# Idle identity products on TensorE, a scaling moved from VectorE to ScalarE, and new order tables in a fused token, state-space and expert kernel

## Chip, cores and metric

The kernel runs on one core of one Trainium2 chip. The metric is device microseconds (us) of one execution; the median of several runs is shown. TensorE (PE in the rows) multiplies matrices, VectorE (DVE) and ScalarE (ACT) work element by element, GpSimd (POOL) does the same more slowly, SyncE (SP) issues DMAs.

## What is computed

Eight independent items go through three layers. Per item (256 image tokens and 128 text tokens, 256 features):

```python
ek = exp(k);  num = exp(w_bias*mask) @ (ek*v);  den = exp(w_bias*mask) @ ek
h = layernorm((sigmoid(q) * num / den) @ out_w + out_b + x)      # 256 tokens
h = concat([h, txt])                                             # 384 tokens
# state-space layer on layernorm(h): widen to 512 channels, 4-tap conv, silu,
# delta = softplus(dt @ W_dt + b_dt), then for 16 states s, along the tokens:
state = state * exp(delta * A[s]) + delta * u * B[s];  y += state * C[s]
h = h + layernorm(x2 + ((y + u*D) * silu(z)) @ W_out)
# experts, two loops, on z = layernorm(h):
for _ in range(2):
    zn = rmsnorm(z);  combine = top-2 groups, top-1 expert in each
    z = z + sum over 8 experts e of combine[e] * (silu(zn @ w1[e]) @ w2[e])
out = h + z
```

## The kernel before

Every engine walks through a list of steps that was written out by hand, in the tables `START` and `PERIOD`. A step has a name and an index (`up.3.1`, `cast.4`), and a suffix: a plus is an item later, a minus an item earlier than the period. `order(engine)` turns START once and PERIOD for each further period into a sequence of (step, index, item); the engine runs the step's branch of one long `if`. Semaphores alone keep the engines right, so a step at the head of an engine's list that has to wait holds up all that stands behind it.

The steps of one item, in the order of the data:

- Token layer: `project` (four parts on TensorE; each part's bank comes free by `tok_kv` on VectorE, L814), `tok_exp`, `mix`, `tok_y`, `turn_mixed`, `ytt`, `mix_out` (L479, L482), `tok_stats`, `tok_norm`, `tok_x2`.
- State-space layer: `turn_x2` (L491), `widen_x`, `tap` and `conv`, `u`, `dbc`, `dt`, `bc`, `delta`, `abs`, `xb`, `ex` (L687), `ope`, `ln` (L691), `del` (L910, L913). Then 16 times: `cast` (TensorE spreads a row of B), `db` (VectorE, L926), `decay` (ScalarE, four exponentials, L712), `scan` (VectorE, L939), `c_times` and `sum` (GpSimd, L1129, L1138; the first item adds up in PSUM by `y_add` on TensorE instead). At the end `widen_z` and `sz` make the gate, `finish` applies it (L951), `mamba_out` projects (L556, L558).
- Experts: `out_stats`, `out_norm`, `zn`, `turn_z` (L569), `high`, `low`, `logits`, `shift`, `lg_exp`, `weigh`, and per loop eight experts: `up` (12 products per half, HP has two banks), `silu` (ScalarE, L738), `down`, `add` (VectorE, L1058). Values of even experts are split in two halves of 16 bits, `hi` (ScalarE, L747), `h_scale` (VectorE, L1011) and `low_h` (GpSimd, L1168), and `down` needs both. Between the loops stand `square`, `pow_z`, `zn.1`, `turn_z.1`, `logits.1`: the turn.

The experts of one item stand between the state-space steps of the next. The first item also splits the experts' weights: `w1_max`, `w2_max` (VectorE, L1063, L1069), `w1_split`, `w2_split` (ScalarE), `w1_low`, `w2_low` (GpSimd), each behind a load that SP issues in its own list (`w1_load`, `w1_again`, `w2_load`, `w2_again`); `w2_plain` loads the blocks that stay unsplit. A helper records most products, so they have one line, L440, and are told apart by their tiles: MP, HP and YP are banks of PSUM.

Lines that say how an engine waits (`silu` and `h_scale`):

```python
if fb % 2 == 0 and NX * i + n:
    act.wait_ge(low_made, NX * i + n - 2 + fb // 2 + 1)
a.activation(to, HP[:, fb % 2, 0:T], ACT.Silu, scale=UNSCALE[:, 0:1]).then_inc(silued, 1)

dve.wait_ge(hi_made, NX * i + n + half + 1)
v.tensor_scalar(HF[:, own, :], HF[:, own, :], HSCALE[:, 0:1], None, ALU.mult).then_inc(h_scaled, 1)
```

Of the kernel before, what the change touches and what calls it, by code (L numbers as in the profile page):

```python
# [13 lines left out]
P = 128  # L14
# [61 lines left out]
        tok_exp.0+ decay.7 w1_split.7 w2_split.0 tok_exp.1+ decay.8 tok_exp.2+ w2_split.2 decay.9 tok_exp.3+
        decay.10 decay.11 w2_split.4 w2_split.6 ytt+ decay.12 decay.13 decay.14 x2t.0+ x2t.1+ decay.15 tap.0+
        tap.1+ tap.2+ u.0+ tap.3+ u.1+ u.2+ u.3+ dt+ abs.0+ abs.1+ abs.2+ abs.3+ high.0 ex+ lg_exp.0 silu.0.0
        silu.0.1 ln+ hi.0.0 silu.0.2 silu.0.3 hi.0.1 silu.1.0 silu.1.1 y_init+ silu.1.2 silu.1.3 silu.2.0
        silu.2.1 decay.0+ hi.2.0 silu.2.2 silu.2.3 hi.2.1  # L80
# [9 lines left out]
        db.11.1 scan.11.1 tok_stats+ db.12.0 scan.12.0 tok_norm+ db.12.1 scan.12.1 tok_x2+ db.13.0 scan.13.0  # L90
        db.13.1 scan.13.1 db.14.0 scan.14.0 db.14.1 scan.14.1 db.15.0 scan.15.0 db.15.1 scan.15.1 conv.0+
        conv.1+ finish.0 finish.1 conv.2+ conv.3+ out_stats.0 out_stats.1 out_stats.2 out_norm bc+ xb.0+ zn.0.0
        zn.0.1 zn.0.2 xb.1+ xb.2+ z xb.3+ low.0 shift.0 ope+ weigh.0 del+ h_scale.0.0 h_scale.0.1 db.0.0+
        add.0.0 add.0.1 scan.0.0+ db.0.1+ scan.0.1+ h_scale.2.0
# [1156 lines left out]
```

## Time and profile before

| | |
|---|---|
| median of 3 runs | 1713.05 us (1712.67 to 1720.95) |
| the profiled execution, its own time | 1711.41 us |
| its span, first to last instruction | 1709.6 us |
| TensorE busy, share of the span | 1531.2 us, 90% |
| VectorE | 1369.0 us, 80% |
| ScalarE | 1097.9 us, 64% |
| GpSimd | 855.6 us, 50% |
| mean granted clock of TensorE | 0.953 |

Busy time is the time in which an engine has an instruction under way. Products of TensorE overlap, so a unit of work is shown with its tail, and its busy share is no measure of how well it is used. In a row of a window the five busy times stand in the order PE, PEld (TensorE's weight loads), DVE, ACT, POOL, then the mean granted clock. The granted clock has two levels, 1.0 (2.4 GHz) and 0.5 (1.2 GHz); a mean between them says how a stretch is shared. The tables call an item by its number from 0.

### The profile page before, as it was taken

How to read it: one execution, taken by the hardware profiler on the slowest of the kernel's cores; microseconds unless marked ns; L12 is line 12 of the kernel's file. 1: busy time of each engine (PE TensorE's matmuls, PEld its weight loads, DVE VectorE, ACT ScalarE, POOL GpSimd, SP SyncE). 2: the span in 40 equal slices, each digit the busy share in tenths (PEclk: the TensorE clock that was granted, in tenths of full speed). 3: DMA queues.
4: the chain of work that ended last, by engine and by line, in shares of the span. 5: the costliest groups of instructions: out<-in, count | busy, mean ns of one | idle time of the engine just before them, and what ended most of it. 6: DMA issues, size and time to landing. Idle time of an engine off the chain costs nothing. (4 is left out here: it accounts for less than half of the span.)

```text
span 1709.6 us, 24171 instructions
## 1 busy us (share of the span) xinstructions
PE 1531.2 (90%) x8696; PEld 1078.4 (63%) x8696; DVE 1369.0 (80%) x2117; ACT 1097.9 (64%) x1727; POOL 855.6 (50%) x490
## 2 busy tenths in 40 slices
PE   6476789999989999899989999999989999789989
PEld 4243456666766666666766666666766676567767
DVE  5999779897999779897899779997999779864232
ACT  1783288665976489665986389665976388653342
POOL 0196237562665437562676427562675427662121
PEclk7798899899989999899999999899989999999999
DMA  7231016450463315550463316550463306540000
GB/s 271 85 110 55 16 24 139 102 107 21 93 142 77 70 31 128 115 107 21 91 145 81 66 28 134 113 107 21 93 142 74 67 20 136 117 100 10 1 1 10
DMA packets 46148, 139.62 MB, mean 82 GB/s; under 512 B 5690, under 2 KB 26684, under 8 KB 45900
## 3 DMA queue, kind: packets, MB, share of 16 engines
q0 software_dynamic: 16128, 88.09, 26.1%
q1 hardware_dynamic: 29900, 49.99, 9.4%
q8 instruction: 69, 1.13, 0.3%
q14 instruction: 51, 0.42, 0.1%
HBM read 46.44 MB, written 3.54 MB: 29 GB/s over the span
## 5 line engine op out<-in xcount | busy, mean ns | idle before, releaser
L440 PE MATMUL YP<-W,HH 128*128 128x256 f16 (+1 forms) x3840 | 628.4, 315 | 7.3 <-POOL HH L1168 5.5
L440 PEld LDWEIGHTS YP<-W,HH 128*128 128x128 f16 (+1 forms) x3840 | 509.5, 135 | 98.1 <-POOL HH L1168 12.0
L440 PE MATMUL HP<-ZNT,W 128*128 128x384 f16 x3072 | 552.6, 332 | 11.4 <-ACT HF L738 9.5
L1129 POOL TENSOR_TENSOR ST<-ST,CB 128x1536 f32<-128x1536 f32 x128 | 449.4, 3511 | 94.9 <-DVE ST L939 94.3
L939 DVE TENSOR_TENSOR_SCAN ST<-DA,MP 128x768 f32<-128x768 f32 x256 | 448.1, 1751 | 19.8 <-ACT DA L712 5.1
L1168 POOL TENSOR_TENSOR HH<-HF,HH 128x768 f16<-128x768 f32 x128 | 218.0, 1730 | 461.1 <-DVE HF L1011 461.1
L440 PEld LDWEIGHTS HP<-ZNT,W 128*128 128x128 f16 x3072 | 301.2, 99 | 227.1 <-issue 29.9
L712 ACT ACTIVATE DA<-DEL,CHAN 128x383 f32<-128x383 f32 x512 | 270.7, 602 | 51.3 <-DVE ST L939 50.5
L926 DVE TENSOR_TENSOR MP<-DU,MP 128x768 f32<-128x768 f32 x256 | 245.1, 957 | 15.6 <-PE MP L440 3.6
L738 ACT ACTIVATE HH<-HP,UNSCALE 128x384 f32<-128x384 f32 x256 | 142.6, 578 | 169.5 <-PE HP L440 88.0
L1058 DVE SCALAR_TENSOR_TENSOR Z<-YP,COMB,Z 128x256 f32<-128x256 f32 x384 | 166.9, 475 | 82.1 <-PE YP L440 81.3
L738 ACT ACTIVATE HF<-HP,UNSCALE 128x384 f32<-128x384 f32 x256 | 142.9, 577 | 72.9 <-PE HP L440 71.8
L1138 POOL DMA_DIRECT2D U<-ST x112 | 99.9, 892 | 83.6 <-DMA U<-ST 66.5
L1011 DVE TENSOR_SCALAR HF<-HF,HSCALE 128x768 f32<-128x768 f32 x128 | 96.7, 766 | 53.0 <-ACT HH L747 53.0
L747 ACT ACTIVATE HH<-HF,HSCALE 128x768 f16<-128x768 f32 x128 | 119.8, 936 | 19.2 <-PE YP L440 15.9
L738 ACT ACT_TABLE_LOAD x86 | 110.3, 1283 | 16.7 <-PE YP L440 15.3
L440 PE MATMUL MP<-X2T,WIN 128*128 128x384 f32 x244 | 92.3, 508 | 7.6 <-ACT SZ L697 4.5
L440 PE MATMUL MP<-BC,PICK 128*128 128x384 bf16 x128 | 43.5, 340 | 52.3 <-DVE MP L926 52.3
L712 ACT ACT_TABLE_LOAD x66 | 84.7, 1283 | 1.2
L440 PEld LDWEIGHTS MP<-X2T,WIN 128*128 128x128 f32 x244 | 45.8, 196 | 35.7 <-ACT SZ L697 6.4
L865 DVE SCALAR_TENSOR_TENSOR ST<-MP,CHAN,ST 128x383 f32<-128x383 f32 (+2 forms) x87 | 52.3, 614 | 17.7 <-ACT ST L663 15.6
L440 PEld LDWEIGHTS MP<-BC,PICK 128*128 128x128 bf16 x128 | 13.0, 102 | 79.7 <-DVE MP L926 74.0
(205 smaller groups left out, 1330.2 us busy)
## 6 DMA issues: line engine op xcount, KB each, us to landing
U<-ST POOLq DMA_DIRECT2D x112, 768.0 KB, 6.2
CB<-rows_c SPq DMA_DIRECT2D x128, 192.0 KB, 3.1
HH<-in_w SPq DMA_DIRECT2D x24, 512.0 KB, 4.7
out_h<-Z SPq DMA_DIRECT2D x8, 384.0 KB, 2.5
X<-in_x SPq DMA_DIRECT2D x8, 256.0 KB, 3.5
W<-in_w SPq DMA_DIRECT2D x4, 512.0 KB, 9.3
H<-in_txt SPq DMA_DIRECT2D x8, 128.0 KB, 3.6
WIN<-in_w_in SPq DMA_DIRECT2D x1, 1024.0 KB, 6.8
```

The costliest lines, as they stand in the source:

```text
L440: return nc.tensor.matmul(out_, lhsT, rhs, start=(k == 0), stop=(k == n - 1))
L712: ins = a.activation(DA[:, n % DAS, m, 1:], DEL[:, m, 1:], ACT.Exp, scale=CHAN[:, m, C_A + s:C_A + s + 1])
L738: a.activation(to, HP[:, fb % 2, 0:T], ACT.Silu, scale=UNSCALE[:, 0:1]).then_inc(silued, 1)
L747: a.activation(HS[:, 0, own, :], HF[:, own, :], ACT.Copy, scale=HSCALE[:, 0:1]).then_inc(hi_made, 1)
L865: ins = v.scalar_tensor_tensor(out=CONV[:, m, j:], in0=xin[:, 0:T - j], scalar=CHAN[:, m, TAPS - 1 - j:TAPS - j], in1=CONV[:, m, j:], op0= ...
L926: v.tensor_tensor(DB.rearrange("p (m t) -> p m t", m=HM), DU[:, own, :], MP[:, 2, 0:T].unsqueeze(1).to_broadcast([P, HM, T]), ALU.mult).th ...
L939: v.tensor_tensor_scan(wide(ST[:, s % RING, own, :]), wide(DA[:, n % DAS, own, :]), DB, 0.0, ALU.mult, ALU.add).then_inc(scanned, 1)
L1011: v.tensor_scalar(HF[:, own, :], HF[:, own, :], HSCALE[:, 0:1], None, ALU.mult).then_inc(h_scaled, 1)
L1058: v.scalar_tensor_tensor(out=z[:, tb, :], in0=y_out(c), scalar=COMB[:, n // E, tb, n % E:n % E + 1], in1=z[:, tb, :], op0=ALU.mult, op1=AL ...
L1129: g.tensor_tensor(ST[:, s % RING], ST[:, s % RING], CB[:, n % CBS, :].unsqueeze(1).to_broadcast([P, M, T]), ALU.mult).then_inc(hc_made, 1)
L1138: g.dma_start(Y[:, :, :], ST[:, s % RING], accum_op=ALU.add).then_inc(y_summed, 16)
L1168: g.tensor_tensor(HS[:, 1, own, :], HF[:, own, :], HS[:, 0, own, :], ALU.subtract).then_inc(low_made, 1)
```

## The change

Four waits of the first item (item 0) get idle products on TensorE: 9 ahead of `turn_mixed`, 20 ahead of `turn_x2.0`, 12 ahead of `dbc` and 5 ahead of `widen_z.0`. Each multiplies the 128x128 identity by itself into a corner of PSUM that nothing reads then. `h_scale` moves from VectorE to ScalarE, as an activation with a scale. All five tables are written anew; of these the diff shows two lines.

```diff
+        IDLE = MP[:, 0, 0:P]
+        BUSY = {("turn_mixed", ()): 9, ("turn_x2", (0,)): 20, ("dbc", ()): 12, ("widen_z", (0,)): 5}
...
             for stage, k, i in order("PE"):
+                if i == 0 and (stage, k) in BUSY:
+                    pe.wait_ge(weights_in[0], ALL_LATER[0])
+                    for n in range(BUSY[stage, k]):
+                        nc.tensor.matmul(IDLE, IDENT[:, :], IDENT[:, :], start=True, stop=True)
...
+                elif stage == "h_scale":
+                    n, half = k
+                    own = slice(2 * half, 2 * half + 2)
+                    act.wait_ge(hi_made, NX * i + n + half + 1)
+                    a.activation(HF[:, own, :], HF[:, own, :], ACT.Copy, scale=HSCALE[:, 0:1]).then_inc(h_scaled, 1)
...
-                elif stage == "h_scale":
-                    n, half = k
-                    own = slice(2 * half, 2 * half + 2)
-                    dve.wait_ge(hi_made, NX * i + n + half + 1)
-                    v.tensor_scalar(HF[:, own, :], HF[:, own, :], HSCALE[:, 0:1], None, ALU.mult).then_inc(h_scaled, 1)
...
-        w1_load.0 w1_load.1 w1_load.2 w2_plain.1 w2_plain.3 w2_plain.5 w2_plain.7 txt_load+ w1_load.3 w1_load.4
+        w2_plain.1 w2_plain.3 w1_load.0 w1_load.1 w1_load.2 w2_plain.5 w2_plain.7 txt_load+ w1_load.3 w1_load.4
```

TensorE at the start of item 0, from `turn_mixed` on. Before:

```order
L471 MATMUL MP<-IDENT,SG 128x128 x4
L479 MATMUL MP<-OW,EK 128x256 x2
L482 MATMUL MP<-WRES,X 128x64 x4
L479 MATMUL MP<-OW,EK 128x256 x2
L482 MATMUL MP<-WRES,X 128x64 x4
L491 MATMUL MP<-IDENT,EK 128x128 x3
L491 MATMUL HP<-IDENT,EK 128x128 x3
L440 MATMUL MP<-X2T,WIN 128x384 x2
L440 MATMUL HP<-X2T,WIN 128x384 x4
```

and now:

```order
L466 MATMUL MP<-IDENT 128x128 x9
L493 MATMUL MP<-IDENT,SG 128x128 x4
L501 MATMUL MP<-OW,EK 128x256 x2
L504 MATMUL MP<-WRES,X 128x64 x4
L501 MATMUL MP<-OW,EK 128x256 x2
L504 MATMUL MP<-WRES,X 128x64 x4
L466 MATMUL MP<-IDENT 128x128 x20
L513 MATMUL MP<-IDENT,EK 128x128 x3
L513 MATMUL HP<-IDENT,EK 128x128 x3
L458 MATMUL MP<-X2T,WIN 128x384 x2
L458 MATMUL HP<-X2T,WIN 128x384 x4
```

Nothing else moved here; the rows with only the identity on the right are the idle products.

TensorE in the turn of item 2 (the row with ZN is `turn_z.1`, WQ `project` and EWT `mix` of item 4, PICK a `cast` of item 3, WR `logits.1`, HP<-ZNT,W `up`, YP<-W,HH `down`). Before:

```order
L440 MATMUL YP<-W,HH 128x256 x4
L440 MATMUL MP<-WQ,X 128x192 x2
L440 MATMUL MP<-BC,PICK 128x384
L569 MATMUL HP<-IDENT,ZN 128x128 x6
L440 MATMUL MP<-WQ,X 128x192 x2
L440 MATMUL YP<-WR,ZNT 128x12 x18
L440 MATMUL MP<-WQ,X 128x192 x2
L440 MATMUL HP<-ZNT,W 128x384 x12
L440 MATMUL MP<-EK,EWT 128x512 x2
```

and now:

```order
L458 MATMUL YP<-W,HH 128x256 x8
L458 MATMUL MP<-WQ,X 128x192 x4
L458 MATMUL MP<-BC,PICK 128x384
L458 MATMUL MP<-WQ,X 128x192 x2
L591 MATMUL HP<-IDENT,ZN 128x128 x6
L458 MATMUL MP<-EK,EWT 128x512 x2
L458 MATMUL YP<-WR,ZNT 128x12 x18
L458 MATMUL HP<-ZNT,W 128x384 x12
L458 MATMUL MP<-EK,EWT 128x512 x2
```

All four `project` and the first `mix` stand ahead of the logits now, and the second `mix` ahead of `up.8.1`. On VectorE, whose lists aren't shown, `tok_kv.0` moved ahead of `add.7.1`, and `tok_kv.1` and `tok_kv.2` ahead of `zn.1`.

ScalarE at the end of item 2's experts (HH<-HP is a `silu` of an odd expert, here 15; HF<-HP one of an even expert, the next item's 0; ZNT<-MP is `high.0`; the two rows ST<-ST 128x1536 are `ex` and `ln` of item 4; SZ is `sz.0`, DA a `decay`, U<-U `y_init`). Before:

```order
L738 ACTIVATE HH<-HP,UNSCALE 128x384 x2
L683 ACTIVATE ST<-MP,CHAN 128x384
L717 ACTIVATE ZNT<-MP 128x768
L738 ACTIVATE HH<-HP,UNSCALE 128x384 x2
L687 ACT_TABLE_LOAD
L687 ACTIVATE ST<-ST 128x1536
L691 ACT_TABLE_LOAD
L691 ACTIVATE ST<-ST 128x1536
L738 ACT_TABLE_LOAD
L738 ACTIVATE HF<-HP,UNSCALE 128x384 x2
L747 ACTIVATE HH<-HF,HSCALE 128x768
```

and now:

```order
L760 ACTIVATE HH<-HP,UNSCALE 128x384 x2
L705 ACTIVATE ST<-MP,CHAN 128x384
L709 ACT_TABLE_LOAD
L709 ACTIVATE ST<-ST 128x1536
L739 ACTIVATE ZNT<-MP 128x768
L713 ACT_TABLE_LOAD
L713 ACTIVATE ST<-ST 128x1536
L760 ACT_TABLE_LOAD
L760 ACTIVATE HH<-HP,UNSCALE 128x384 x2
L719 ACTIVATE SZ<-MP 128x384
L734 ACT_TABLE_LOAD
L734 ACTIVATE DA<-DEL,CHAN 128x383 x4
```

`ex`, `high.0` and `ln` moved ahead of the last two `silu` of expert 15, and `sz.0`, the first `decay` and `y_init` ahead of the next item's first `silu`.

On VectorE, `w2_max.4` and `w2_max.6` moved from places ahead of `bc` and `ope` to one behind `del` in item 0, and `ope` and `del` of item 1 from behind `low.0` and `shift.0` of item 0 to ahead of its `zn.0`. On ScalarE a `decay.8` moved between `silu.7.1` and `silu.7.2`.

## Rows read from the trace of the kernel before

**Rows 1.** Windows by item: us, busy of five engines (x instructions), PEclk, DMA, GB/s

```profile
0.00:72.00 72.00, 41.44 (x103) 25.06 (x103) 50.43 (x88) 28.40 (x46) 4.70 (x11) 0.81 0.59 204
216.40:414.00 197.60, 180.69 (x1047) 127.15 (x1044) 170.52 (x258) 139.63 (x217) 106.05 (x61) 0.97 0.39 83
607.60:799.80 192.20, 181.41 (x1071) 129.50 (x1070) 169.11 (x261) 135.43 (x214) 105.58 (x61) 0.97 0.41 87
1379.10:1558.50 179.40, 159.09 (x981) 114.89 (x980) 141.69 (x209) 117.66 (x184) 101.55 (x56) 0.96 0.42 89
```

**Rows 2.** TensorE's waits from 414 to 1379 us: total, times, longest

```profile
PE MP L440 <- DVE MP L926: 18.6, 18, 1.7
```

**Rows 3.** Timeline of TensorE in the head: start, us, what, [idle before]

```profile
14.32 2.08 PE L440 MATMUL MP<-EK,EWT 128*128 128x512 f32 x4
19.95 0.63 PE L471 MATMUL MP<-IDENT,SG 128*128 128x128 f32 x4 [3.55 <-DVE SG L823]
21.27 1.84 PE L479 MATMUL MP<-OW,EK 128*128 128x256 f32 x4 [0.69 <-ACT EK L647]
...
26.31 1.81 PE L482 MATMUL MP<-WRES,X 65*128 65x64 f32 x8
34.82 0.90 PE L491 MATMUL MP<-IDENT,EK 128*128 128x128 f32 x3 [6.70 <-DVE EK L852]
...
36.94 2.93 PE L440 MATMUL MP<-X2T,WIN 128*128 128x384 f32 x4 [0.58 <-ACT X2T L653]
...
49.42 4.24 PE L440 MATMUL MP<-U,WX 128*128 128x384 f32 x8 [4.55 <-ACT U L670]
```

**Rows 4.** The same work of item 1: a window as in rows 1, a timeline row

```profile
141.00:145.00 4.00, 3.73 (x24) 3.39 (x24) 3.81 (x3) 2.18 (x5) 3.87 (x2) 1.00 0.00 0
...
198.33 2.75 PE L440 MATMUL MP<-U,WX 128*128 128x384 f32 x8
```

**Rows 5.** Timeline of TensorE in mamba_out: two products with the identity

```profile
773.40 0.61 PE L558 MATMUL MP<-IDENT,X2T 128*128 128x128 f32 x4
```

**Rows 6.** VectorE by line: min/median/max ns; busy us, mean ns

```profile
L1069 DVE TENSOR_REDUCE W2MAX<-HH x3: 1210/1210/1211, 48.7 to 51.0; 128x1 f32<-128x1024 f32 x3
...
L913 DVE TENSOR_TENSOR DU<-DEL,U 128x1536 f32<-128x1536 f32 x8 | 14.1, 1758 | 0.3
```

**Rows 7.** Timeline of TensorE in the turn of item 2

```profile
687.67 1.89 PE L440 MATMUL YP<-W,HH 128*128 128x256 f32 x8
692.37 0.92 PE L440 MATMUL MP<-WQ,X 65*128 65x192 f32 x4 [2.81 <-DVE EK L814]
...
699.63 4.05 PE L440 MATMUL HP<-ZNT,W 128*128 128x384 f16 x12
...
709.78 2.12 PE L440 MATMUL HP<-ZNT,W 128*128 128x384 f16 x12 [0.16 <-ACT HH L738]
```

**Rows 8.** Window of the half clock in that turn

```profile
694.00:704.20 10.20, 9.28 (x45) 6.39 (x46) 9.45 (x32) 6.29 (x13) 7.04 (x4) 0.50 0.74 154
```

**Rows 9.** The scaling on VectorE, the high half on ScalarE, the decays

```profile
L1011 DVE TENSOR_SCALAR HF<-HF,HSCALE x128: 595/616/2865, 228.3 to 1689.1; 128x768 f32<-128x768 f32 x128
...
L747 ACT ACTIVATE HH<-HF,HSCALE x128: 919/936/938, 222.8 to 1688.1; 128x768 f16<-128x768 f32 x128
...
L712 ACT ACTIVATE DA<-DEL,CHAN 128x383 f32<-128x383 f32 x512 | 270.7, 602 | 51.3 <-DVE ST L939 50.5
```

**Rows 10.** Timeline of ScalarE around ex and ln

```profile
794.55 1.28 ACT L687 ACT_TABLE_LOAD   x1
795.84 1.48 ACT L687 ACTIVATE ST<-ST 128x1536 f32<-128x1536 f32 x1
...
801.44 1.12 ACT L738 ACTIVATE HF<-HP,UNSCALE 128x384 f32<-128x384 f32 x2
```

**Rows 11.** TensorE's waits from 1379.1 us to the end

```profile
PE MP L440 <- DVE MP L926: 7.6, 5, 4.5
PE MP L556 <- DVE SZ L951: 5.4, 1, 5.4
```

More of the change, by code:

```diff
@@ L67 @@
+        cast.7 y_add.6 cast.8 y_add.7 project.0+ cast.9 y_add.8 project.1+ cast.10 project.2+ project.3+ y_add.9
+        mix.0+ y_add.10 cast.11 mix.1+ y_add.11 turn_mixed+ cast.12 mix_out+ y_add.12 cast.13 turn_x2.0+
         turn_x2.1+ y_add.13 cast.14 y_add.14 cast.15 y_add.15 widen_x.0+ widen_x.1+ y_add.16 widen_x.2+
-        widen_x.3+ mamba_out.0 mamba_out.1 mamba_out.2 dbc+ delta.0+ delta.1+ delta.2+ turn_z.0.0 turn_z.0.1
-        delta.3+ turn_z.0.2 widen_z.0+ cast.0+ logits.0 up.0.0 up.0.1 up.1.0 up.1.1 up.2.0 down.0.0 down.0.1
@@ L70 @@
-        down.0.2 up.2.1 down.1.0
+        widen_x.3+ mamba_out.0 mamba_out.1 dbc+ mamba_out.2 delta.0+ delta.1+ delta.2+ delta.3+ widen_z.0+
+        cast.0+ widen_z.1+ widen_z.2+ turn_z.0.0 turn_z.0.1 turn_z.0.2 logits.0 up.0.0 widen_z.3+ up.0.1 cast.1+
+        up.1.0 up.1.1 cast.2+ up.2.0 up.2.1 down.0.0 down.0.1 down.0.2 down.1.0 up.3.0 down.1.1 cast.3+ down.1.2
+        down.2.0 up.3.1 down.2.1 cast.4+ down.2.2 up.4.0 down.3.0 down.3.1 cast.5+ up.4.1 down.3.2 up.5.0
+        project.0++ cast.6+ up.5.1 up.6.0 down.4.0 down.4.1 down.4.2 down.5.0 up.6.1 cast.7+ down.5.1 down.5.2
@@ L76 @@
[L76 to L80, printed above, removed]
+        tok_exp.0 tok_exp.1 tok_exp.2 tok_exp.3 ew_exp a_prep ytt x2t.0 x2t.1 tap.0 tap.1 tap.2 u.0 tap.3 u.1
@@ L81 @@
+        silu.7.1 silu.7.2 silu.7.3 decay.8+ decay.9+ tok_exp.0++ square.0 decay.10+ tok_exp.1++ square.1
+        square.2 tok_exp.2++ tok_exp.3++ high.1 decay.11+ silu.8.0
     """,
@@ L90 @@
[L90 to L94, printed above, removed]
+        db.7.0 scan.7.0 db.7.1 scan.7.1 db.8.0 scan.8.0 db.8.1 scan.8.1 tok_kv.0+ db.9.0 scan.9.0 db.9.1
@@ new lines @@
+        tok_kv.1+ scan.9.1 tok_kv.2+ db.10.0 scan.10.0 tok_kv.3+ db.10.1 scan.10.1 tok_y.0+ db.11.0 scan.11.0
+        tok_y.1+ db.11.1 scan.11.1 db.12.0 scan.12.0 tok_stats+ tok_norm+ db.12.1 tok_x2+ scan.12.1 db.13.0
+        scan.13.0 db.13.1 scan.13.1 db.14.0 scan.14.0 db.14.1 scan.14.1 db.15.0 scan.15.0 db.15.1 scan.15.1
+        conv.0+ conv.1+ finish.0 finish.1 conv.2+ conv.3+ out_stats.0 out_stats.1 bc+ xb.0+ out_stats.2 xb.1+
+        xb.2+ out_norm xb.3+ ope+ del+ zn.0.0 zn.0.1 zn.0.2 z low.0 db.0.0+ shift.0 scan.0.0+ db.0.1+ scan.0.1+
@@ new lines @@
+        down.11.2-- up.13.0-- widen_x.0 widen_x.1 up.13.1-- widen_x.2 widen_x.3 down.12.0-- down.12.1--
+        down.12.2-- up.14.0-- down.13.0-- mamba_out.0- mamba_out.1- mamba_out.2- dbc up.14.1-- delta.0
+        down.13.1-- down.13.2-- delta.1 delta.2 up.15.0-- delta.3 turn_z.0.0- turn_z.0.1- turn_z.0.2-
+        down.14.0-- up.15.1-- down.14.1-- down.14.2-- cast.0 widen_z.0 down.15.0-- widen_z.1 up.0.0- down.15.1--
+        down.15.2-- up.0.1- logits.0- cast.1 up.1.0- up.1.1- up.2.0- up.2.1- down.0.0- down.0.1- down.0.2-
@@ L154 @@
-        add.13.2-- zn.0.1- zn.0.2- z- xb.1 xb.2 xb.3 low.0- add.14.0-- add.14.1-- ope del h_scale.0.0-
-        add.14.2-- add.15.0-- add.15.1-- add.15.2-- db.0.0 shift.0- h_scale.0.1- weigh.0- add.0.0- add.0.1-
-        scan.0.0 h_scale.2.0- db.0.1 scan.0.1
+        shift.1-- scan.10.0- tok_y.1 db.10.1- scan.10.1- db.11.0- scan.11.0- db.11.1- scan.11.1- weigh.1--
+        add.8.0-- tok_stats add.8.1-- add.8.2-- db.12.0- scan.12.0- tok_norm db.12.1- add.9.0-- scan.12.1-
+        tok_x2 add.9.1-- db.13.0- add.9.2-- scan.13.0- db.13.1- scan.13.1- db.14.0- add.10.0-- scan.14.0-
```

142 lines of the change are left out of this document (74 added, 68 removed).

## Prediction

> **What bounds the kernel now.** I read the windows by item first: one stretch runs from an item's first `up` on TensorE to the next item's. In the third item [rows 1] the stretch is 192.2 us long and TensorE is busy for 181.4 of them, VectorE for 169.1, ScalarE for 135.4, GpSimd for 105.6. The reader is to see that TensorE is the bound from the first `up` (216.4 us) on, that VectorE stands close behind it, and that only 10.8 us per item are idle on TensorE. The six stretches from 216.4 to 1379.1 us take 1162.7 / 6 = 193.8 us on average. Two parts differ. Up to 72 us TensorE is busy for 41.4 of 72.0 at a mean granted clock of 0.81, and what bounds is one chain through all engines. From 1379.1 to 1558.5 TensorE idles for 20.3 us, because no further item's work is there to fill in.
>
> Next the waits of TensorE over five whole stretches [rows 2]: 18.6 us behind the L926 product on VectorE, 3.7 per item. Then TensorE's own rows in the head [rows 3], and, further below, in the turn from the first expert loop to the second.
>
> **The change, part by part.** All terms are against the profiled execution's own 1711.4 us (span 1709.6 and 1.8 around it); the median of the runs, 1713.05, is 1.6 above.
>
> *Idle products in the head.* After each of three long waits of the first item (3.55, 6.70 and 4.55 us) TensorE ran at the lower level, 1.2 GHz, for work on the chain [rows 3]: `mix_out` took from 21.27 to 28.12, 6.85 us, against 3.73 in the second item with the clock at full, 2.4 GHz [rows 4]; `dbc` took 4.24 against 2.75 [rows 3, 4]; the first `widen_x` took 2.93 us, half of which a doubled clock takes away. If the idle products keep the clock up, 3.1 + 1.5 + 1.5 = 6.1 us go. What a product costs is bounded by two products with the identity in `mamba_out`, 0.61 us with their tail [rows 5], so 0.30 each: 9, 20 and 12 are 2.7, 6.1 and 3.7 us, inside their waits. At the lower clock they would be twice that and run past the waits by 1.9, 5.5 and 2.8 us, 10 in all. So this term lies between -6 and +10. I take **-4.5**, near the row at full clock, because each group follows work at once. The five before `widen_z` cover a wait nobody stands behind; VectorE is then busy with `ope` and `del`: 0.
>
> *Order of the head.* Two maxima of w2, 1.2 us each [rows 6], move behind `del`, directly ahead of the first scan; one of them stood in the chain already, ahead of `ope`. **+1**. SP now issues two w2 blocks ahead of the first w1 blocks; the maxima of w1 stand behind `tok_y` on VectorE in both orders, and the loads have until then: 0. Later, `ope` and `del` of the second item (four wide operations of 1.76 us [rows 6] and a smaller one, some 8 us) move ahead of the first item's `zn`, so ahead of its first `up`. About 6 of them lengthen that path, 3 come back since two `widen_z` are done in it: **+3**. The second item's scans start earlier by it. Head in sum: -0.5.
>
> *The turn.* Between the last `down` of the first loop, which ends at 689.56, and `up.8` at 699.63 lie 10.1 us [rows 7]: TensorE first waits 2.81 us for the small product on VectorE that frees the next `project`, and the clock falls to 0.5 from 694.0 to 704.2 [rows 8], so that `up.8.0` takes 4.05 us where one at the full clock takes 2.12 [rows 7]. In the new order VectorE makes that small product ahead of the last additions, three `project` and one `mix` stand ahead of the logits, and the chain add, square, power, scale, transpose still sets the end. Worked through by the same durations, `up.8` starts at about 8.8 us, 1.3 earlier, with a `mix` (2.1 with its tail [rows 3]) already done, and `up.8.0` itself is 1.9 shorter if the clock is up: 5 us in all. At the lower clock the last 1.9 stay and the work ahead of it takes some 1.5 more: 2 us; **-3.5** per item.
>
> *The scaling.* VectorE loses 128 operations of 0.62 us, ScalarE gains 128 that I price by the neighbouring one from the same values, 0.94 us [rows 9]: 15 us per item more, on an engine with 57 us free per item [rows 1]. The lower end is 0, all hidden; the upper is in the rivals. The Trainium skill (ScalarE: Activation LUTs, section Rules for kernel authors) says to multiply on VectorE and not on ScalarE; the rows agree that one operation is dearer there, and by that rule alone the sum would be 1711 + 128 x 0.32 = 1752 were all of it on the path, which TensorE's hold on the stretch speaks against. What does reach TensorE is new order on ScalarE: `ex` and `ln` now stand ahead of the last two `silu` of an item. From the last `delta` on, a table load and `ex` (1.28 + 1.48), another load and `ln`, a third load and two `silu` (1.12) are some 9.5 us [rows 10], against about 8 us of products on TensorE before it needs them: 1.6. A `decay` (four of 0.60 [rows 9]) with two table loads now stands between the halves of expert 7's `silu`, 5 us less 3 of cover: 1.7. The rest I put at 0. **+3.5** per item.
>
> *VectorE relieved.* Of the 3.7 us per item that TensorE waits behind L926 [rows 2], about half goes: **-2** per item. The rest stays where `tok_norm` and the additions stand between steps 11 and 14.
>
> Per item -3.5 + 3.5 - 2 = -2, over seven stretches -14. In the last shared stretch TensorE waits 7.6 us for L926 and 5.4 for the gate at L951 [rows 11]; the last item's scans start earlier against the item before, and I take another **-6** there. Sum: 1711.4 - 0.5 - 14 - 6 = **1691 us**.
>
> **The rivals.**
> *ScalarE becomes what TensorE waits for* (slower). Each new operation stands between two `silu`, and `up` cannot pass the second `silu` behind it, since HP has two banks; the low half on GpSimd, which `down` needs, starts later too. If half of the 16 scalings per item delay `up` by 0.94, that is 7.5 us per item, so +5.5 net; over seven stretches +38, with no gain at the end: about **1745**. It decides from the point where the new waits for ScalarE exceed 5.5 us per item (3.5 + 2). For it: up to four `up` in a row now stand without a `down` between. Against it: the 42 us that ScalarE would still have free per item.
> *The clock is not held and the stalls eat the rest* (no change). The idle products end before the wait does and the clock falls just the same; the turn gives 2 instead of 3.5, so -0.5 per item, -3.5 in all; head +3, last stretch -4: **1707**. That is also the case in which the change does not do what it says.
> *Everything holds* (faster than forecast). The turn stays at the full clock (-5), the stalls on ScalarE are covered by slack in the order (+1), -2 on VectorE: -6 per item, -42, with -4 in the head and -6 at the end: **1660**. For it: the turn has work for TensorE in place of a 2.81 us gap; against it: the turn in [rows 8] is at the lower clock, and the mean granted clock of the other stretches, 0.97 in the first as in the third [rows 1], says that theirs are too.
>
> **How the numbers follow.** Forecast 0.45 (1677 to 1703 by its own bounds), everything holds 0.17, no change 0.22, ScalarE in the way 0.16. A measurement of this kernel tells about 0.5% (8.6 us) from no change. Faster takes the forecast and the fast case, less the few parts of the forecast that end above 1704.5: 0.60; within: 0.24; slower: 0.16. The range leaves out half of the fast case and most of the slow one: 1660 to 1726, which holds the head's worst bound (+10) too.
>
> **What would show it.** Right: `mix_out` of the first item near 3.8 us and `dbc` near 2.8; first `up` at about 216 us; `up.8` about 9 us behind the last `down` of loop one; waits of TensorE behind L926's successor halved; stretches of about 191 us; ScalarE busy for 150 us of each. Wrong: a first `up` later than 222, or ScalarE's `silu` as the first name among TensorE's waits with more than 5 us per item, or stretches of 195 and more.

## The result: 1.1% slower, and the profile after

The changed kernel takes **1733.7 us** (median of 4 runs, 1731.5 to 1735.4), the kernel before 1712.9 beside it on the same chip: a ratio of 1.0111, 95% interval 1.0084 to 1.0137. Forecast were 1691 us and a range from 1660 to 1726. The profiled execution took 1731.5 us (span 1729.6). Where the 20 us lie, from the first `up` of each item on TensorE and the end of the last `down` (us):

| stretch | before | after | difference | forecast |
|---|---|---|---|---|
| up to the first `up` | 216.4 | 225.7 | +9.3 | -0.5 |
| first item's | 197.6 | 192.8 | -4.8 | -2 |
| the next five together | 965.1 | 975.6 | +10.5 | -10 |
| the seventh (last shared) | 179.4 | 178.6 | -0.8 | -8 |
| the last item's | 147.2 | 153.0 | +5.8 | 0 |

The windows by item of the kernel after, columns as in [rows 1]:

```profile
225.70:418.50 192.80, 178.58 (x1037) 125.06 (x1035) 160.95 (x239) 139.56 (x216) 104.90 (x61) 0.97 0.40 85
616.40:810.20 193.80, 179.78 (x1071) 127.31 (x1070) 165.86 (x245) 148.70 (x230) 104.70 (x61) 0.99 0.41 86
1394.10:1572.70 178.60, 159.47 (x973) 115.02 (x973) 136.40 (x191) 128.81 (x196) 100.78 (x56) 0.95 0.42 89
1572.70:1725.70 153.00, 144.19 (x923) 106.03 (x921) 30.41 (x100) 72.40 (x109) 29.05 (x19) 0.98 0.01 3
```

In the third item ScalarE gained 13.3 us (148.70 against 135.43), close to the 15 forecast. VectorE lost 16 instructions, but only 3.2 us (165.86 against 169.11): 12.5 us of scalings went, so some 9 us of longer work came. TensorE is idle for 14.0 us instead of 10.8.

TensorE's waits over five whole stretches of the kernel after (total us, times, longest):

```profile
PE YP L458 <- DVE Z L1080: 13.9, 10, 1.5
PE YP L458 <- ACT HH L760: 12.9, 10, 1.4
PE MP L458 <- DVE EK L841: 12.0, 14, 1.4
PE MP L513 <- DVE EK L879: 11.1, 5, 2.2
PE MP L458 <- DVE MP L953: 7.7, 14, 0.9
PE MP L458 <- DVE BC L914: 5.2, 5, 1.0
```

The wait behind the small product of VectorE (L953, before L926) fell from 18.6 [rows 2] to 7.7, as forecast. L760 is `silu`, whose stalls were forecast. Grown beyond the forecast are two waits on VectorE: L879, `tok_x2`, which TensorE needs for the turn of x2, is new, and L1080, the weighted addition that frees a bank of YP, had cost less in the kernel before:

```profile
PE YP L440 <- DVE Z L1058: 3.3, 5, 0.7
```

VectorE's own timeline of the third item shows where they come from:

```profile
722.24 4.24 DVE L1050 TENSOR_TENSOR TOP<-PR 128x12 f32<-128x12 f32 x1
...
738.16 1.74 DVE L966 TENSOR_TENSOR_SCAN ST<-DA,MP 128x768 f32<-128x768 f32 x1
739.82 4.16 DVE L879 TENSOR_SCALAR EK<-H,MV_T,RSTD 128x256 f32<-128x256 f32 x3
743.90 0.47 DVE L1080 SCALAR_TENSOR_TENSOR Z<-YP,COMB,Z 128x256 f32<-128x256 f32 x1
```

GpSimd's at the same places:

```profile
722.70 3.75 POOL L1151 TENSOR_TENSOR ST<-ST,CB 128x1536 f32<-128x1536 f32 x1
...
739.98 3.52 POOL L1151 TENSOR_TENSOR ST<-ST,CB 128x1536 f32<-128x1536 f32 x1 [1.74 <-DVE ST L966]
```

and the same two operations of VectorE in the third item of the kernel before:

```profile
701.67 0.16 DVE L1028 TENSOR_TENSOR TOP<-PR 128x12 f32<-128x12 f32 x1
...
735.89 1.05 DVE L852 TENSOR_SCALAR EK<-H,MV_T,RSTD 128x256 f32<-128x256 f32 x3
```

An operation on 12 elements (L1050, in `weigh.1`) takes 4.24 us and ends at 726.48, where GpSimd's wide multiplication `c_times.11` ends at 726.45. `tok_x2`, three operations that took 1.05 us in the kernel before, takes 4.16 and ends at 743.98, the multiplication `c_times.12` at 743.50. Both stand, in the new order, directly behind the second scan of a step, and that scan's end is what GpSimd's multiplication waits for. `shift.0` likewise, behind the second scan of step 0: 3.73 us, and 0.84 where nothing holds it (a_swap3, below). I call such a step *held*. The additions (L1080) and the scans beside the same multiplications keep their 0.47 and 1.75 us; they take an operand from YP or MP, which are PSUM, while L1050 and L879 read and write tiles of SBUF alone. Not every step on SBUF alone is held: in `shift.0` two reductions of one tile (L1028, L1029) keep their 0.17 us each beside the multiplication, and only the subtraction of two tiles behind them (L1030) takes 3.09. The Trainium skill (SBUF — State Buffer, section Who interferes with whom) has this as a port pair that VectorE and GpSimd share and lock for a whole instruction; the trace agrees in each held step as to the ends; the starts (722.24 on VectorE, 722.70 on GpSimd) don't show who had the pair first. The clue had stood in [rows 9]: the longest scaling on VectorE took 2865 ns with a median of 616, and it ran beside a low half on GpSimd and ended 0.4 us behind it.

A fourth held step stands in the list of waits above (L914, 5.2 us in five items): the last subtraction of `bc`, beside a low half (`low_h.14.1`) that GpSimd's new order puts further back. By line, after and before, min/median/max in ns:

```profile
L914 DVE TENSOR_TENSOR BC<-DU x8: 554/1970/1973, 53.5 to 1375.0; 32x384 bf16<-32x384 f32 x8
...
L887 DVE TENSOR_TENSOR BC<-DU x8: 554/554/556, 57.6 to 1365.6; 32x384 bf16<-32x384 f32 x8
```

No run below undoes it alone. The kernel before has held steps of its own, of which the new order freed one: the first operation of `tok_norm` (L843) took 2.44 us there beside a low half, in six of eight items, and takes 0.47 now.

The head, TensorE's timeline of the kernel after ([rows 3] answers to it; L466 are idle products):

```profile
16.84 2.17 PE L466 MATMUL MP<-IDENT 128*128 128x128 f32 x18
20.35 0.63 PE L493 MATMUL MP<-IDENT,SG 128*128 128x128 f32 x4 [1.34 <-DVE SG L850]
21.67 1.45 PE L501 MATMUL MP<-OW,EK 128*128 128x256 f32 x4 [0.69 <-ACT EK L669]
...
26.32 1.81 PE L504 MATMUL MP<-WRES,X 65*128 65x64 f32 x8
27.92 6.91 PE L466 MATMUL MP<-IDENT 128*128 128x128 f32 x40
34.84 0.55 PE L513 MATMUL MP<-IDENT,EK 128*128 128x128 f32 x3
```

The nine products ended 1.34 us ahead of the turn of mixed, and `mix_out` ran from 21.67 to 28.13, 6.46 us, at the lower clock still (before 6.85, forecast 3.7). The turn and `up.8` of the third item, timeline and window of TensorE ([rows 7, 8]):

```profile
692.29 3.62 PE L458 MATMUL YP<-W,HH 128*128 128x256 f32 x16
...
701.90 3.51 PE L458 MATMUL MP<-EK,EWT 128*128 128x512 f32 x4 [1.14 <-DVE EK L841]
705.25 0.60 PE L458 MATMUL YP<-WR,ZNT 128*128 128x12 f16 x18
705.71 2.11 PE L458 MATMUL HP<-ZNT,W 128*128 128x384 f16 x12
```

```profile
695.90:705.70 9.80, 7.24 (x42) 4.16 (x41) 7.24 (x14) 6.60 (x17) 8.45 (x6) 0.83 0.77 154
```

`up.8.0` takes 2.11 us instead of 4.05, with a granted clock of 0.83 instead of 0.72 over the like 10 us before, but it starts 9.8 us behind the last `down` of the first loop, no sooner than before (10.1), with a `mix` now done in between.

### The profile page after: what moved, and what is told of

Read it like the earlier page. It is cut to its first block and busy times, and to the rows that moved or that the text cites. A ratio compares the mean times of both kernels' runs of the same rounds, so it can differ in the third digit from the quotient of the medians.

```text
span 1729.6 us, 24354 instructions
## 1 busy us (share of the span) xinstructions
PE 1545.9 (89%) x8788; PEld 1080.7 (62%) x8788; DVE 1337.7 (77%) x1989; ACT 1205.7 (70%) x1855; POOL 849.8 (49%) x490
## 5 line engine op out<-in xcount | busy, mean ns | idle before, releaser
L458 PE MATMUL HP<-ZNT,W 128*128 128x384 f16 x3072 | 545.8, 330 | 3.1 <-ACT HH L760 0.7
L458 PEld LDWEIGHTS HP<-ZNT,W 128*128 128x128 f16 x3072 | 296.3, 99 | 222.7 <-issue 18.1
L1190 POOL TENSOR_TENSOR HH<-HF,HH 128x768 f16<-128x768 f32 x128 | 210.7, 1654 | 306.7 <-ACT HF L774 305.4
L953 DVE TENSOR_TENSOR MP<-DU,MP 128x768 f32<-128x768 f32 x256 | 245.1, 957 | 25.9 <-PE MP L458 11.9
L760 ACT ACTIVATE HF<-HP,UNSCALE 128x384 f32<-128x384 f32 x256 | 144.6, 579 | 163.3 <-PE HP L458 160.2
L1080 DVE SCALAR_TENSOR_TENSOR Z<-YP,COMB,Z 128x256 f32<-128x256 f32 x384 | 167.3, 473 | 112.7 <-PE YP L458 111.1
L760 ACT ACTIVATE HH<-HP,UNSCALE 128x384 f32<-128x384 f32 x256 | 143.4, 578 | 80.1 <-PE HP L458 77.9
L769 ACT ACTIVATE HH<-HF,HSCALE 128x768 f16<-128x768 f32 x128 | 118.7, 933 | 13.3 <-PE YP L458 10.2
L774 ACT ACTIVATE HF<-HF,HSCALE 128x768 f32<-128x768 f32 x128 | 117.9, 927 | 1.4
L578 PE MATMUL MP<-WOUT,SZ 128*128 128x256 f32 x192 | 47.4, 391 | 5.4 <-DVE SZ L978 5.3
```

The costliest lines, as they stand in the source:

```text
L458: return nc.tensor.matmul(out_, lhsT, rhs, start=(k == 0), stop=(k == n - 1))
L769: a.activation(HS[:, 0, own, :], HF[:, own, :], ACT.Copy, scale=HSCALE[:, 0:1]).then_inc(hi_made, 1)
L774: a.activation(HF[:, own, :], HF[:, own, :], ACT.Copy, scale=HSCALE[:, 0:1]).then_inc(h_scaled, 1)
L953: v.tensor_tensor(DB.rearrange("p (m t) -> p m t", m=HM), DU[:, own, :], MP[:, 2, 0:T].unsqueeze(1).to_broadcast([P, HM, T]), ALU.mult).th ...
L1080: v.scalar_tensor_tensor(out=z[:, tb, :], in0=y_out(c), scalar=COMB[:, n // E, tb, n % E:n % E + 1], in1=z[:, tb, :], op0=ALU.mult, op1=AL ...
L1190: g.tensor_tensor(HS[:, 1, own, :], HF[:, own, :], HS[:, 0, own, :], ALU.subtract).then_inc(low_made, 1)
```

## The experiments

Theories: **T1**, held steps: VectorE's moved steps collide with GpSimd's multiplication. **T2**: the scaling makes ScalarE what TensorE waits for. **T3**: the new order in the head (`ope` and `del` of the second item ahead of the first item's `zn`). **T4**: the idle products. In the edits, a name with a point is an entry of an order table; times are medians, ratios are against the kernel before in the same group of runs (1713 to 1716 us).

### One part alone, or one part undone

**a_swap3**, VectorE's table of the change:

```diff
- scan.11.1- weigh.1--     ...  scan.12.1- tok_x2   ...  scan.0.1 shift.0-
+ weigh.1-- scan.11.1-     ...  tok_x2 scan.12.1-   ...  shift.0- scan.0.1
```

> The changed kernel (1733.7 us), with three steps of VectorE exchanged with the scan ahead of them: weigh.1 ahead of the second scan of step 11, tok_x2 ahead of that of step 12, shift.0 ahead of that of step 0. Collision theory (T1): each of the three stands directly behind the scan whose end starts GpSimd's wide multiplication, and is held until that ends; so weigh.1 falls from 7.1 to 3.0 us, tok_x2 from 4.15 to 1.05, shift.0 from 3.73 to 0.84, TensorE's wait of 2.2 us ahead of the turn of x2 and the longest waits behind the additions (1.4 us each) go, some 4 us per item: 1700 to 1712. ScalarE theory (T2): the scalings and the new order on ScalarE are what TensorE waits for, the three steps have slack: within 4 us of 1734. Head theory (T3): the 9 us of the first item are all that counts: within 4 us of 1734.

Measured 1730.1 us, ratio 1.0078 (1.0053 to 1.0103): next to nothing against the changed kernel, and not T1's 1700 to 1712. (Its profiled execution, 1738.1 us, is the slowest of the four.) The three steps took 3.0, 1.06 and 0.84 us, as T1 has it, and the third item's second loop fell from 110.1 to 106.8 us, but its first loop rose from 79.5 to 83.3. TensorE's, ScalarE's, VectorE's and GpSimd's timelines in that loop say why:

```profile
635.68 2.87 PE L458 MATMUL HP<-ZNT,W 128*128 128x384 f16 x12 [2.16 <-ACT HF L760]
```

```profile
635.05 1.05 ACT L760 ACTIVATE HF<-HP,UNSCALE 128x384 f32<-128x384 f32 x2 [2.73 <-POOL HH L1190]
```

```profile
627.34 0.26 DVE L1026 TENSOR_SCALAR LG<-YP,UNSCALE 128x36 f32<-128x36 f32 x1 [1.51 <-PE YP L458]
...
628.09 1.75 DVE L966 TENSOR_TENSOR_SCAN ST<-DA,MP 128x768 f32<-128x768 f32 x1
```

```profile
629.92 3.44 POOL L1151 TENSOR_TENSOR ST<-ST,CB 128x1536 f32<-128x1536 f32 x1 [30.04 <-DVE ST L966]
633.32 3.24 POOL L1190 TENSOR_TENSOR HH<-HF,HH 128x768 f16<-128x768 f32 x2
```

Ahead of its scan `shift.0` (L1026) waits for the logits, the scan waits behind it, GpSimd's `c_times.0` behind the scan, the low halves (L1190) behind that, `silu.2.0` for the low halves and `up.2.1` for `silu.2.0`. The experiment undid the collisions and made a chain through four engines. `shift.0` where the change has it is held 2.9 us for nothing: VectorE then waits 5.7 us for `lg_exp.0` anyway.

**b_act**, the kernel before with 16 scalings per item moved from VectorE's tables into ScalarE's:

```diff
- dve.wait_ge(hi_made, NX * i + n + half + 1)
- v.tensor_scalar(HF[:, own, :], HF[:, own, :], HSCALE[:, 0:1], None, ALU.mult).then_inc(h_scaled, 1)
+ act.wait_ge(hi_made, NX * i + n + half + 1)
+ a.activation(HF[:, own, :], HF[:, own, :], ACT.Copy, scale=HSCALE[:, 0:1]).then_inc(h_scaled, 1)
```

> The kernel before (1713 us) with the scaling of the unsplit values alone on ScalarE, each behind the same neighbour as in the changed kernel; all other work in the old order, and no idle products. T1: VectorE is relieved of 11.8 us per item, its three steps stay where they were, so no collision is new: 1690 to 1712. T2: TensorE waits for ScalarE's silu for 2 to 5 us more per item: 1727 to 1750, silu the first name among its waits. T3: no change, within 4 us of 1713.

Measured 1844.2 us, ratio 1.0758: far beyond T2's own 1750. The first of TensorE's waits over five stretches:

```profile
PE YP L439 <- POOL HH L1167: 53.6, 15, 5.0
```

It is not `silu` that TensorE waits for but the low half on GpSimd, which comes after the scaling: 10.7 us per item where the kernel before has 0.8. So in the old order the move costs 129 us, and the changed kernel, with the same move, new tables and idle products, is 110 us faster.

**b_idle**, the kernel before with the idle products; **a_noidle**, the changed kernel without (`BUSY = {}`).

> The kernel before (1713 us) with the idle products alone, old order. Theory: mix_out still at the lower clock (6.5 us, its nine idle products end too early), the first dbc 2.8 us and the first widen_x 1.5 us instead of 4.2 and 2.9; the first scan starts 3 to 4 us earlier (67 to 69 us), of which 0 to 3 reach the first up; 1709 to 1713. Rival: the idle products run past their waits or delay the weight loads, first up later than 217 us, above 1716.

> The changed kernel (1733.7 us) without its idle products. Theory: they are no cause of the loss; the first scan starts about 3 us later, first up at 225 to 229, 1733 to 1738. Rival: they cost what the head lost: first up near 217, 1724 to 1727.

Measured: b_idle 1702.8 us, ratio 0.994 (0.992 to 0.996), 0.6% faster and below its 1709 to 1713; a_noidle 1734.2, as the changed kernel. T4 falls. In a_noidle the first `up` comes at 230.9 us instead of 225.7, and nothing of that is left where the third item starts (617.0 and 616.4). In b_idle's profile the nine products happened to start and end later:

```profile
17.02 2.17 PE L451 MATMUL MP<-IDENT 128*128 128x128 f32 x18
20.23 0.63 PE L478 MATMUL MP<-IDENT,SG 128*128 128x128 f32 x4 [1.04 <-DVE SG L830]
21.54 1.13 PE L486 MATMUL MP<-OW,EK 128*128 128x256 f32 x4 [0.69 <-ACT EK L654]
```

and `mix_out` took 3.7 us. The first `up` is 2.0 us earlier only, though, and the five middle stretches take 957.8 us where the kernel before has 965.1; no idle product runs in them. Why they are shorter stays open.

### The changed kernel with one more part turned back

**a_dve**: the scaling back on VectorE, in the new tables (its 16 entries per item put behind `db.0.1`, `db.1.0`, `db.2.1`, `db.4.1`, `db.6.1`, `db.10.1`, `scan.12.0`, `db.14.1`, `finish.1` and the next item's `xb.0`). **a_act2**, on ScalarE:

```diff
- abs.3 ex high.0- ln silu.15.2-- silu.15.3-- sz.0 decay.0 y_init silu.0.0- silu.0.1- hi.0.0-
+ abs.3 silu.15.2-- silu.15.3-- ex high.0- ln sz.0 silu.0.0- silu.0.1- decay.0 hi.0.0- y_init
- decay.8 silu.7.2- silu.7.3-
+ silu.7.2- silu.7.3- decay.8
```

**a_head**: in the opening order `ope+ del+` behind `low.0` instead of ahead of `zn.0.0` on VectorE, and on ScalarE `ln+`, `decay.0+`, `y_init+`, `decay.1+` behind the first `silu`. **a_all2**: a_swap3, a_act2 and a_head together.

> The changed kernel (1733.7 us) with the scaling back on VectorE, its sixteen steps per item put into the new order at the places that the old one had as nearly as its waits allow; tables, idle products and collisions as changed. The scaling alone cost 129 us in the old order, where the low halves came late to TensorE. If the scaling on ScalarE is what the new order still pays for (T2): 1705 to 1722, below the changed kernel by over 12. If VectorE, with its three held steps, is what sets the pace (T1): 12 us per item more work there, 1740 to 1790. If the head alone: within 4 us of 1734.

> The changed kernel (1733.7 us) with another order on ScalarE alone: the last two silu of an item ahead of ex, decay.8 behind the last silu of expert 7, decay.0 behind the next item's first two silu and y_init behind its first high half. T2 (stalls of silu behind ex, ln and the decays, 12.9 us of TensorE's waits in five items): these go, 2 to 3 us per item, 1712 to 1722. T1: the time is set by VectorE's held steps, and what ScalarE gives is taken back by them: 1730 to 1735.

> The changed kernel (1733.7 us) with ope and del of the second item behind the first item's low half instead of ahead of its zn (and ln, decays and y_init on ScalarE behind the first silu, since they wait for them). Head theory: first up at 214 to 218 us instead of 225.7, and the 8 to 11 us are kept to the end: 1722 to 1727. Rival: the second item's scans start later by as much, its first up stays at 418: 1731 to 1737.

> The changed kernel with all three edits: the three steps of VectorE ahead of their scans, the other order on ScalarE, ope and del of the second item behind the first item's low half. If the collisions and the order on ScalarE each hide the other (the exchange of the three steps alone gained 3.3 us in the second expert loop and lost 3.8 in the first, to silu), both together give 3 to 6 us per item and the head 8: 1685 to 1705, below the kernel before. If another engine sets the pace: 1718 to 1727, the head alone.

All four missed. Measured: 1907.8 (ratio 1.1104), 1800.8 (1.0487), 1739.9 (1.0132) and 1782.2 us (1.0381). a_dve says little of T2: its low halves come late as in b_act (TensorE's first wait is `POOL HH L1190` again, 58.8 us in five items), which is my choice of places. In a_act2 TensorE no longer waits for the last two `silu`, but for `sz.0`, which stands behind `ex` and `ln` and comes later. TensorE's first waits there, from 450 to 1440 us:

```profile
PE MP L458 <- ACT SZ L719: 19.4, 9, 3.0
PE YP L458 <- DVE Z L1080: 19.0, 14, 2.4
```

a_head tells T3: the first `up` comes at 221.9 us, 3.8 earlier, but the first item's own first loop then takes 87.1 us instead of 75.5, and the second item starts at 427.2 instead of 418.5. About half of the head's 9.3 us is thus lent to the first stretch, which is 4.8 us shorter than before, and not lost. a_all2 carries a_act2's order, and `sz.0` is the first of its waits too; the other two edits take back only 19 us of a_act2's loss.

### Two exchanges, and each alone

**a_swap2**: a_swap3 with `shift.0` left behind its scan. **b_x2**: the kernel before, `tok_x2 scan.12.1-` made `scan.12.1- tok_x2`.

> The changed kernel (1733.7 us) with weigh.1 and tok_x2 ahead of their scans, but shift.0 left behind its own: ahead of the second scan of step 0 it had waited for the logits, so that scan, GpSimd's first multiplication and the low halves behind it came 3 us later, and silu.2.0 and up.2.1 waited 2.7 and 2.2 us in every item. Collision theory: the second expert loop keeps its gain (106.5 to 108 us instead of 110.5), the first stays at 79.5: 3 to 5 us per item, 1708 to 1718. Rival (something in the whole ring of engines sets the pace, and what one loop gains the other loses): 1728 to 1734 as with all three exchanged.

> The kernel before (1713 us) with tok_x2 behind the second scan of step 12 instead of ahead of it, one exchange of neighbours. Collision theory: tok_x2 starts as GpSimd's multiplication of step 12 does and takes 4.1 us instead of 1.05; it ends 4.8 us later, TensorE waits 2 to 4.5 us ahead of the turn of x2 in each of seven items: 1724 to 1740. Rival (order only, no collision): tok_x2 ends 1.75 us later, at most 1.3 us of wait: 1713 to 1721.

a_swap2: **1709.7 us**, ratio to the kernel before 0.9969 (0.9954 to 0.9985): the two exchanges take back 24 us, all of the loss and 3 us more. Two of TensorE's waits, then VectorE's timeline:

```profile
PE YP L458 <- DVE Z L1080: 7.1, 5, 1.4
PE MP L513 <- ACT X2T L675: 7.0, 5, 1.4
```

```profile
716.17 0.16 DVE L1050 TENSOR_TENSOR TOP<-PR 128x12 f32<-128x12 f32 x1
...
731.41 1.06 DVE L879 TENSOR_SCALAR EK<-H,MV_T,RSTD 128x256 f32<-128x256 f32 x3 [1.21 <-POOL RSTD L1141]
```

L1050 is back at 0.16 us; the wait for L879 is gone, and the same products (L513) now wait 7.0 us for ScalarE instead; that behind L1080 is halved. The five middle stretches take 955.1 us, 10 less than before, which is the forecast's -2 per item. But b_idle, in the old order, has 957.8: against it the new order gains 0.5 per item, and no run has the two exchanges without the idle products. So what of the -2 is the new order's is not shown.

b_x2: 1718.8 us, ratio 1.0023. T1's 1724 to 1740 missed: `tok_x2` took 1.03 us behind its scan. The reason stands on GpSimd, whose order before has `beta`, which waits for `tok_x2`, ahead of `c_times.12`; the change put it behind. So this collision takes two moves, on two engines.

**a_w** and **a_x2**: only `weigh.1`, only `tok_x2` exchanged. **a_beta**, GpSimd's table alone:

```diff
- pow2 c_times.12- sum.12- beta
+ pow2 beta c_times.12- sum.12-
```

> The changed kernel (1733.7 us) with weigh.1 alone ahead of the second scan of step 11. Collision theory: weigh.1 falls from 7.1 to 3.0 us, the wait behind the first addition of expert 8 (down.9.1, 1.5 us) and what it delays go, tok_x2 stays at 4.15: 1.5 to 2.5 us per item, 1716 to 1724. If the gain of both exchanges (24 us) is weigh.1's alone: 1708 to 1712. If it is tok_x2's alone: 1731 to 1735.

> The changed kernel with tok_x2 alone ahead of the second scan of step 12. Collision theory: tok_x2 falls from 4.15 to 1.05 us and TensorE's 2.2 us ahead of the turn of x2 go or shrink, weigh.1 stays at 7.1: 1.5 to 2.5 us per item, 1716 to 1724; with a_w the gains add up to about 24 us. If they do not add (either alone removes the wait that counts): 1709 to 1714 in both.

> The changed kernel with GpSimd's order alone changed: beta, which waits for tok_x2, ahead of the multiplication of step 12 instead of behind it; VectorE's order untouched. If the multiplication beside it is what holds tok_x2: 4.15 falls to 1.05 us, and the time goes where a_x2's goes or a little above (the multiplication and its sum come 1.5 to 2 us later): 1714 to 1726. If the place in VectorE's order is what makes it long: it stays at 4.1 and the time at 1732 to 1738.

Measured 1720.8 (ratio 1.0040, 1.0020 to 1.0061), 1712.6 (0.9985) and 1715.1 us (0.9998). Thirteen and 21 us, and 24 for both: the gains do not add up. In a_x2 `weigh.1` still takes 7.1 us and TensorE still waits 14.4 us behind L1080 in five items; in a_w TensorE still waits 11.1 us for `tok_x2`, as in the changed kernel, and only 4.7 behind L1080. Either exchange alone thus gains more than half while the other's wait stays whole, so these waits are no measure of what each step costs, and why the gains overlap stays open. a_beta leaves VectorE's order as changed; VectorE's and GpSimd's timelines:

```profile
736.57 1.74 DVE L966 TENSOR_TENSOR_SCAN ST<-DA,MP 128x768 f32<-128x768 f32 x1
738.23 1.04 DVE L879 TENSOR_SCALAR EK<-H,MV_T,RSTD 128x256 f32<-128x256 f32 x3
```

```profile
739.35 1.83 POOL L1144 TENSOR_TENSOR H<-H,ROW 128x768 f32<-128x768 f32 x1 [2.70 <-DVE EK L879]
741.12 3.44 POOL L1151 TENSOR_TENSOR ST<-ST,CB 128x1536 f32<-128x1536 f32 x1
```

`tok_x2` directly behind the scan, with no multiplication beside it, takes 1.04 us. For `tok_x2` T1 is shown: it is the multiplication at its side, not the place behind the scan. For `weigh.1` and `shift.0`, which were only exchanged on VectorE, it rests on their rows: the ends with GpSimd's, and the old durations once they stand ahead of the scan.

### The last item, the turn, the head, and a better version

**a_swap2_last**: a_swap2, with the last item's scaling on VectorE (`order` skips `h_scale` on the one engine or the other by item; places as in a_dve). **b_idle_kv**: b_idle with `tok_kv.0` ahead of `add.7.1` instead of behind `scan.9.0`. **b_idle16**: b_idle with 16 instead of 9 products ahead of `turn_mixed`.

> As a_swap2, and in the last item alone the scaling goes back to VectorE, which has no further item's scans there. If the scaling on ScalarE is what made the last item's stretch 154.0 us instead of 148.1: 148 to 150 again, and 3 to 6 us less than a_swap2. Rival (it is the order): within 1.5 us of a_swap2.

> The kernel before with the idle products, and with tok_kv.0 ahead of two additions instead of behind a scan, as the changed kernel has it. The idle products alone gave 1702.8 us. If TensorE's 2.8 us of wait for tok_kv.0 at the turn (14.1 us in five items) are paid at the end: up to 2 us per item less, 1690 to 1700. Rival (the next wait of the turn, for zn and the square behind it, takes their place): 1701 to 1705.

> The kernel before with the idle products, sixteen instead of nine ahead of the turn of mixed. Where the nine left 1.0 us of idle time ahead of it the clock stayed at full and mix_out took 3.8 us, where they left 1.3 us and more it fell and mix_out took 6.3 to 6.5. Sixteen take some 3.9 us and leave none: the clock stays, x2 is there at 32 us instead of 35, first up at 213 to 215, 1700 to 1704, with less spread than b_idle (1701.7 to 1711.5). Rival: the sixteen run past the wait and x2 comes no earlier: 1703 to 1712.

a_swap2_last: 1713.5 us, no gain; the last item's first loop took 80.3 us instead of 74.2. Whether its 5.8 us more come from the scaling or from the new order stays open. b_idle_kv: 1705.7 us, no better than b_idle: TensorE's wait for it fell from 14.1 to 1.8 us in five items, and that behind VectorE's small product (L933) rose from 16.7 to 31.7. b_idle16: 1705.8 us, ratio 0.9941 (0.9921 to 0.9961), above its 1700 to 1704 and within noise of b_idle; TensorE's timeline in its head:

```profile
17.34 3.73 PE L451 MATMUL MP<-IDENT 128*128 128x128 f32 x32
20.91 0.60 PE L478 MATMUL MP<-IDENT,SG 128*128 128x128 f32 x4
22.20 1.13 PE L486 MATMUL MP<-OW,EK 128*128 128x256 f32 x4 [0.69 <-ACT EK L654]
```

No gap is left, and `mix_out` runs at full.

**a_swap2_16**: a_swap2 with those 16 products. **a_swap2_16_d8**: besides, on ScalarE, `decay.8` behind `silu.7.3` and `sz.3` instead of ahead of `silu.7.2`.

> a_swap2 (1709.7 us) with sixteen idle products ahead of the turn of mixed instead of nine. Theory: x2 comes at 32 to 33 us instead of 35, first up 2 to 4 us earlier, kept to the end: 1705 to 1709, faster than both kernels. Rival: x2 comes earlier, but the first scan or the later stretches take it back: 1709 to 1713.

> As a_swap2_16, with decay.8 behind the last silu of expert 7 and the gate sz.3: two table loads fewer on ScalarE, but decay.8 ends at 3 us later. If TensorE's 1.4 us ahead of down.7.0 are paid: 1 to 1.5 us per item less, 1696 to 1702. Rival: the scans of step 8 wait 2.9 us for decay.8 and the turn's work on VectorE comes later by as much, which TensorE then waits for: 1706 to 1716.

Measured 1706.1 us, ratio 0.9955 (0.9941 to 0.9969), and 1732.9 us, ratio 1.0112. The first beats both kernels, as do b_idle and b_idle16, which are no slower; none of these three can be told from the others. So of the change's parts the idle products, in the old order, are the one that is shown to pay: on top of them, the moved scaling and the new tables, with the two exchanges, add nothing that these runs can show. The theory for a_swap2_16 missed in part: its time fits, but the first `up` comes no sooner than in a_swap2 (227.3 and 227.7 us); the first item's stretch is the shorter one (188.7 and 192.2). The second run, far above both its ranges, shows what comes of removing a stall that I had forecast. VectorE's and TensorE's timelines in it:

```profile
686.84 1.75 DVE L966 TENSOR_TENSOR_SCAN ST<-DA,MP 128x768 f32<-128x768 f32 x1 [4.28 <-DMA U<-ST]
```

```profile
689.72 0.50 PE L458 MATMUL MP<-BC,PICK 128*128 128x384 bf16 x1 [4.50 <-DVE MP L953]
```

`decay.8`, now behind `sz.3`, which itself waits 2.2 us for its product, ended at about 686.8 us, and the scan began at 686.84; the row names a DMA that came at about that time. TensorE waits 4.5 us for the small product (L953) that stands behind that scan on VectorE, where it had waited 1.4 for `silu`.

## Why the prediction was wrong, point by point

- **VectorE relieved, -2 per item: the step that failed.** The relief itself is there (18.6 to 7.7 us behind the small product, 2.2 per item). What failed is that the step counted only what leaves VectorE. Three of its steps moved directly behind the scans that start GpSimd's multiplication, and I put what that does to them at nothing. They are held 4.1, 3.1 and 2.9 us; two of them (`weigh.1`, `tok_x2`) turn stretches of 191.0 us (a_swap2) into 195.1, +4 per item, and `bc` is a fourth that I left out. With the two undone the middle comes out at the forecast -2 per item, but by luck in its parts: over the five items the first loop gives -1.8, the turn +0.3 and the second loop -0.6.
- **The scaling, hidden: right in the new order as far as the waits show, and wrong as to why.** I weighed ScalarE's load against TensorE's. b_act shows that the price lies in lateness: each scaling stands ahead of a low half on GpSimd. I named that path in the slow rival, with 7.5 us per item (its sum, with the head's -0.5, is 1749 and not 1745); it is 17 in the old order (stretches of 209.9 us against 193.0). In the new order TensorE's waits show none for a low half in the five items (4.0 us before); a run that takes the scaling off ScalarE with its low halves in time is missing.
- **Stalls on ScalarE, +3.5 per item: right place, smaller.** `down.7.0` waits 1.39 us behind `decay.8` (forecast 1.7), `down.15.0` 1.19 behind `ex` and `ln` (1.6). They are the better bargain: a_act2 and a_swap2_16_d8, which remove both and the first of them, are slower by 67 and 27 us (a_act2 also moves `decay.0` and `y_init`, so not all of its 67 need be theirs).
- **The turn, -3.5 per item: the clock came, the earlier start did not.** `up.8.0` takes 2.11 us instead of 4.05 in the third item, but from the last `down` to `up.8` it is 10.4 us on average over the five items, before 9.8. TensorE's wait for `tok_kv` (L841, before L814), which the new order was to take away, fell only from 14.1 to 12.0 us; it is split into more and shorter ones.
- **Idle products, -4.5.** `dbc` fell from 4.24 to 2.85 us and the first `widen_x` from 2.93 to 1.56, as forecast; `mix_out` did not: the nine products had ended 1.34 us ahead of the turn, and the clock fell. In the changed kernel the end sees nothing of it.
- **Head order, +3: it was +10.** From the last scan of the first item to its first `up` it is 44.7 us instead of 35.0; but 4.8 of it come back at once, and a_head shows that putting it off costs more.
- **The last stretch, -6, and the last item, 0.** Even without held steps they give -3.7 and +5.8 (a_swap2). The last item has no other work under its chain, and I had no term for it.

So of the 43 us between 1691 and 1733.7, 24 are the two held steps. The rest is a_swap2's distance from the forecast, by stretches: 8 us in the head and the first item together, 4 in the seventh, 6 in the last. Two of my three signs of being wrong came, a first `up` later than 222 us and stretches of 195; the third, `silu` as the first of TensorE's waits, did not.

## What to carry to other kernels

A step's duration belongs to its place: before a step is moved, look which engine's work its new neighbour starts, and whether a step of that kind has a long maximum beside a short median in the trace. Idle time of the bound engine is no list of gains: removing one wait of 1.4 us per item cost 27 us here (4.3 per item), because what was put behind it came later than the wait had been. And test an exchange of two neighbours one at a time; the three together hid a gain of 24 us behind a new chain.

## What the chip showed that I had not expected

- A VectorE operation on 12 elements took 4.24 us beside GpSimd's multiplication and 0.16 us without it; held steps end with GpSimd's operation, while scans and additions with an operand in PSUM, and reductions of one tile of SBUF, keep their time beside it.
- Nine idle products kept TensorE's granted clock in the head or not, and the runs part by the idle time that they left ahead of the next product: with 0.84 us (a_all2) and 1.04 (b_idle) it stayed at full, 2.4 GHz, with 1.34 us (the change), 1.55 (b_idle_kv) and 1.69 (a_swap2) it fell to half, and `mix_out` took 6.5, 6.9 and 7.1 us instead of 3.7. Sixteen left none.
